# Feed-forward of a fused layer: weights in host order, w1 in four chunk buffers, w2 once per layer

## What was changed

On the host w1, w2 and the parameters are laid out as the kernel uses them: w1 as 22 chunks of [128, 2048] (a and g of 128 hidden units), w2 as one [128, 22 x 1024] block, the parameters as columns. In the last chunk, 42 hidden units wide, a and g lie side by side at columns 0 and 64, and are multiplied together as 106 columns. w2 has one buffer for the whole layer, w1 four chunk buffers; all are loaded by requests at the start of the layer norm and then chunk by chunk as buffers come free. The stage borders within the feed-forward are taken out, all eight PSUM banks are used, and VectorE takes a from its bank, adds the bias and multiplies with gelu(g) in one operation; ScalarE's copy of a is gone.

```diff
             for hh in range(2):
...
-                for pr, (gi, g0, gw, mi, wd, sp) in enumerate(pairs):
...
-                stage_end(k0 + 4 + 2 * hh)
-                w.wait_ge(S["w2a"], 16 * (hx + 1))
-                w.wait_ge(S["w2b"], 32 * (hx + 1))
+                for m in range(NHC):
+                    cn = NHC * hx + m
+                    w.wait_ge(S[f"w1s{cn % 4}"], 16 * (cn // 4 + 1))
+                    w1s = b["w1s"][cn % 4]
+                    for sp in range(2):
+                        pr = 2 * m + sp
+                        if pr >= 4:
+                            w.wait_ge(S["mid"], 44 * hx + pr - 3)
+                        elif hx > 0:
+                            w.wait_ge(S["dn_ev"], 16 * (hx - 1) + 10 + 2 * pr)
+                        for part in range(2 if m < NHC - 1 else 1):
+                            wd = 128 if m < NHC - 1 else 106
+                            for k in range(8):
+                                mm = pe.matmul(
+                                    oct_[2 * (pr % 4) + part][0:wd, :],
+                                    w1s[:, part * 1024 + k * 128:part * 1024 + k * 128 + wd],
+                                    b["hln"][:, k * T + hlo + sp * 512:k * T + hlo + sp * 512 + 512],
+                                    start=(k == 0), stop=(k == 7))
+                        mm.then_inc(S["up"], 1)
+                w.wait_ge(S["w2"], 64 * (l + 1))
                 for g in range(16):
                     sp, m = g // 8, g % 8
-                    w.wait_ge(S["dn_ev"], 16 * hx + g - 3)
+                    if g >= 8:
+                        w.wait_ge(S["dn_ev"], 16 * hx + g - 7)
+                    else:
+                        w.wait_ge(S["mid"], 44 * hx + 40 + g // 2 + 1)
                     for kc in range(NHC):
...
+                        w.wait_ge(S["mid"], 44 * hx + 2 * kc + sp + 1)
+                        mm = pe.matmul(oct_[g % 8],
...
-                stage_end(k0 + 5 + 2 * hh)
+            stage_end(k0 + 4)
...
-                    dve.tensor_tensor(
-                        out=b["mid", hh][0:wd, mcg * 1024 + sp * 512:mcg * 1024 + sp * 512 + 512],
-                        in0=b["asc", hh][0:wd, j * 512:(j + 1) * 512], in1=b["glu", hh][0:wd, :],
-                        op=ALU.mult).then_inc(S["mid"], 1)
+                    dve.scalar_tensor_tensor(
+                        out=b["mid"][0:wd, m * 1024 + sp * 512:m * 1024 + sp * 512 + 512],
+                        in0=oct_[2 * (pr % 4)][0:wd, :], scalar=lt[0:wd, 16 + m:17 + m],
+                        in1=b["glu"][pr % 2][0:wd, :], op0=ALU.add,
+                        op1=ALU.mult).then_inc(S["mid"], 1)
...
             stage_end(k0 + 2)
+            for cn in range(4):
+                pool.dma_start(out=b["w1s"][cn][:, :],
+                               in_=W["w1"][l, cn]).then_inc(S[f"w1s{cn}"], 16)
+            for i, lo in enumerate((0, 6, 12, 17)):
+                hi = (6, 12, 17, 22)[i]
+                pool.dma_start(out=b["w2"][:, lo * 1024:hi * 1024],
+                               in_=W["w2"][l, :, lo * 1024:hi * 1024]).then_inc(S["w2"], 16)
             stage_end(k0 + 3)
...
+            for cn in range(4, 2 * NHC):
+                w.wait_ge(S["up"], 88 * l + 2 * (cn - 4) + 2)
+                pool.dma_start(out=b["w1s"][cn % 4][:, :],
+                               in_=W["w1"][l, cn % NHC]).then_inc(S[f"w1s{cn % 4}"], 16)
+            stage_end(k0 + 4)
```

More of the change, by code:

```diff
@@ L157 @@
     "tp qf kf sc s_max p_exp p_rec p_nrm pt_tr pt_dve pt_act ot_pv ot_ev "
-    "params par_tr par_ev w_wo "
+    "params w_wo "
     "st_sq st_mm st_rows st_rstd st_nmr st_bc st_bce hln "
-    "w1a0 w1a1 w1g0 w1g1 w2a w2b up_a up_g a_ev g_ev mid dn_mm dn_ev "
+    "w1s0 w1s1 w1s2 w1s3 w2 up g_ev mid dn_mm dn_ev "
     "s_ld0 s_ld1 silu sg x_ld0 x_ld1 x_ld2 x_ld3 fin_tr fin_ev o_st0 o_st1 o_st2 o_st3"
@@ L269, in build_program @@
         "wqkv": [2, D, 1536], "q_scale": [2, 64], "k_scale": [2, 64],
-        "wo": [2, 512, D], "ln_g": [2, D], "ln_b": [2, D],
-        "w1": [2, D, 2 * HID], "b1": [2, 2 * HID], "w2": [2, HID, D], "b2": [2, D],
+        "wo": [2, 512, D], "par": [2, 128, 24 + 2 * NHC],
+        "w1": [2, NHC, 128, 2048], "w2": [2, 128, NHC * 1024],
     }
@@ L299, in build_program @@
     qs_t = ar.alloc("qs_t", [128, 128], F32)
-    lt = ar.alloc("lt", [128, 16 + 2 * NHC], F32)
-    b2_t = ar.alloc("b2_t", [128, 8], F32)
+    lt = ar.alloc("lt", [128, 24 + 2 * NHC], F32)
     y = ar.alloc("y", [128, NCH * (T + 1)], F32)
@@ L385, in build_program @@
                                  "cqs", "sqs", "cks", "sks")))
[L386 to L389, removed]
+        ar.free(*b["pn"], *b["pz"], *b["ptf"], b["q_feat"], b["k_feat"], b["v_tok"])
         b["wo"] = ar.alloc(f"wo_sb{l}", [128, 4 * 1024], BF16)
         ar.free(b["wo"], b["o_nrm"])
+        b["w2"] = ar.alloc(f"w2_{l}", [128, NHC * 1024], BF16)
+        b["w1s"] = [ar.alloc(f"w1s{l}{j}", [128, 2048], BF16) for j in range(4)]
         b["hln"] = ar.alloc(f"hln{l}", [128, NCH * T], BF16, side="right")
@@ L397, in build_program @@
         ar.free(b["srow"], b["sqs2"], b["rmr"], b["hsc"])
[L398 to L407, removed]
+        b["mid"] = ar.alloc(f"mid{l}", [128, NHC * 1024], BF16)
+        b["glu"] = [ar.alloc(f"glu{l}{j}", [128, 512], BF16) for j in range(2)]
+        ar.free(b["w2"], *b["w1s"], b["mid"], *b["glu"])
         ar.free(b["hln"])
@@ L419, in build_program @@
     norm_key = [0] * 16 + [1] * 16 + [2] * 32 + [3] * 32
[L420 to L426, removed]
+    oct_ = [P1[:, i * 512:(i + 1) * 512] for i in range(4)] + quad
     def mla_block(ii):
@@ L743, in tensor_program @@
                     mm.then_inc(S["ot_pv"], 1)
[L745 to L757, removed]
+            k0 = 9 + 4 * l
             stage_end(k0 + 1)
@@ L821, in tensor_program @@
+                w.wait_ge(S["w2"], 64 * (l + 1))
                 for g in range(16):
                     sp, m = g // 8, g % 8
-                    w.wait_ge(S["dn_ev"], 16 * hx + g - 3)
+                    if g >= 8:
+                        w.wait_ge(S["dn_ev"], 16 * hx + g - 7)
+                    else:
+                        w.wait_ge(S["mid"], 44 * hx + 40 + g // 2 + 1)
                     for kc in range(NHC):
                         wk = 128 if kc < 21 else 42
[L826 to L830, removed]
+                        w.wait_ge(S["mid"], 44 * hx + 2 * kc + sp + 1)
+                        mm = pe.matmul(oct_[g % 8],
+                                       b["w2"][0:wk, kc * 1024 + m * 128:kc * 1024 + m * 128 + 128],
+                                       b["mid"][0:wk, kc * 1024 + sp * 512:kc * 1024 + sp * 512 + 512],
@@ L1109, in vector_program @@
                         in_=P1[0:64, at:at + 512]).then_inc(S["ot_ev"], 1)
-            k0 = 9 + 7 * l
+            k0 = 9 + 4 * l
             stage_end(k0 + 1)
@@ L1152, in vector_program @@
                 w.wait_ge(S["st_bce"], 4 * (hx + 1))
-                w.wait_ge(S["par_ev"], 5 * (l + 1))
+                w.wait_ge(S["params"], 16 * (l + 1))
                 for c in range(NCH):
@@ L1170, in vector_program @@
                 hlo = hh * 1024
[L1171 to L1174, removed]
-                    w.wait_ge(S["g_ev"], 44 * hx + pr + 1)
-                    dve.tensor_tensor(
-                        out=b["mid", hh][0:wd, mcg * 1024 + sp * 512:mcg * 1024 + sp * 512 + 512],
-                        in0=b["asc", hh][0:wd, j * 512:(j + 1) * 512], in1=b["glu", hh][0:wd, :],
-                        op=ALU.mult).then_inc(S["mid"], 1)
-                stage_end(k0 + 4 + 2 * hh)
+                for pr in range(44):
+                    m, sp = pr // 2, pr % 2
+                    wd = 128 if m < NHC - 1 else 42
+                    w.wait_ge(S["dn_mm"], 16 * hx)
+                    w.wait_ge(S["up"], 44 * hx + pr + 1)
+                    w.wait_ge(S["g_ev"], 44 * hx + pr + 1)
+                    dve.scalar_tensor_tensor(
[3 more added lines that the diff above has]
+                        op1=ALU.mult).then_inc(S["mid"], 1)
                 for g in range(16):
@@ L1184, in vector_program @@
                     dst = ych(m, hlo + sp * 512, 512)
[L1185 to L1188, removed]
+                    b2 = lt[:, 16 + 2 * NHC + m:17 + 2 * NHC + m]
+                    dve.scalar_tensor_tensor(out=dst, in0=oct_[g % 8], scalar=b2, in1=dst,
+                                             op0=ALU.add, op1=ALU.add).then_inc(S["dn_ev"], 1)
+            stage_end(k0 + 4)
         for tt in range(NTT):
@@ L1385, in scalar_program @@
             stage_end(k0 + 3)
+            w.wait_ge(S["params"], 16 * (l + 1))
             for hh in range(2):
                 hx = 2 * l + hh
[L1389 to L1392, removed]
-                    w.wait_ge(S["mid"], 44 * hx + pr - 1)
-                    act.activation(out=b["asc", hh][0:wd, j * 512:(j + 1) * 512],
```

(79 more changed lines are left out.)

## What the kernel has to compute

```python
xn = layernorm(x)                       # x: [8, 2048, 1024], one [2048, 1024] per core
s = latent_attention(xn)                # 16 heads, causal
x_ = xn
for l in range(2):
    h = shift_token(x_)
    q, k, v = split(h @ wqkv[l])        # 8 heads of 64, window 512
    x_ = x_ + local_attention(q, k, v) @ wo[l]
    h = shift_token(x_)
    h = (h - mean(h)) / sqrt(var(h) + 1e-5) * ln_g[l] + ln_b[l]
    a, g = split(h @ w1[l] + b1[l])     # w1: [1024, 5460], a and g 2730 wide
    h = a * gelu(g, exact)
    x_ = x_ + h @ w2[l] + b2[l]         # w2: [2730, 1024]
out = x + s * silu(x_)
```

## Baseline

| what | us |
|---|---|
| median of 3 runs (3880.74 to 3909.91) | 3884.07 |
| the profiled execution: its own time | 3876.76 |
| its span, slowest core (others 3844.3 to 3870.3) | 3874.9 |
| TensorE matmuls busy, of the span | 2753.2 (71%) |
| VectorE, ScalarE, GpSimd busy | 1240.2, 1418.9, 216.6 |
| layer 0: parameters turned by TensorE, from to | 1722.2 to 1731.4 |
| layer 0: feed-forward, first w1 request to next layer | 1917.76 to 2487.07 |
| layer 1: feed-forward, first w1 request to final stage | 3157.34 to 3722.91 |
| layer 0: output product and layer norm | 1741 to 1918 |

### Profiler output for the unedited kernel

How to read it: one execution, slowest core, us unless ns; L and a number is a source line. 1 busy time by engine, 2 the same in 40 slices (tenths; PEclk the granted TensorE clock), 3 DMA queues, 4 the chain that set the end, 5 groups by cost and what they waited for, 6 DMA issues and landing times.

```text
span 3874.9 us, 39324 instructions; the slowest of 8 cores (3844.3 to 3874.9 us)
## 1 busy us (share of the span) xinstructions
PE 2753.2 (71%) x12144; PEld 1179.5 (30%) x12144; DVE 1240.2 (32%) x2606; ACT 1418.9 (37%) x2337; POOL 216.6 (6%) x208
## 2 busy tenths in 40 slices
PE   2475776766677868877297797786887639779742
PEld 1131122222223334442043343333444114334322
DVE  6457730000001754434510110284444431101112
ACT  1102336666662357751032032046774113103110
POOL 0000000000000310000000000040000000000030
PEclk9985887777778955558698898895555969889875
DMA  2401220000003200000173263200000036245134
GB/s 73 76 1 44 75 60 17 24 18 17 25 9 109 34 1 1 1 12 0 30 92 53 39 89 46 55 1 1 1 2 12 0 52 87 36 61 85 29 110 151
DMA packets 117331, 157.41 MB, mean 41 GB/s; under 512 B 31578, under 2 KB 84444, under 8 KB 116106
## 3 DMA queue, kind: packets, MB, share of 16 engines
q0 software_dynamic: 86624, 82.83, 15.1%
q1 hardware_dynamic: 30508, 72.08, 6.0%
HBM read 208.35 MB, written 29.36 MB: 61 GB/s over the span
## 4 chain that ended last, share of the span: by engine, by line
PE 44%; DVE 17%; ACT 13%; issue 11%; DMA 9%; POOLq 3%; POOL 1%; DVEq 1%; SPq 1%; ACTq 0%
PE P L828 8%; PE P L813 7%; PE P L805 7%; ACT pn L1348 5%; DVE misc L1091 4%; PE P L595 4%; PE P L616 4%; PE P L630 2%; POOLq L1417 2%; DMA w1a<-w 2%; ACT ptb L1279 2%; DMA x_ld<-x 2%; PE P L781 2%; PE P L765 2%; DMA w1g<-w 1%
## 5 line engine op out<-in xcount | busy, mean ns | idle before, releaser
L805 PE MATMUL P<-hln,w1a 128*128 128x512 bf16 (+1 forms) x1408 | 339.2, 384 | 155.6 <-DMA w1a<-w 155.6
L1279 ACT ACTIVATE ptb<-P,misc 128x1024 bf16<-128x1024 f32 (+7 forms) x384 | 318.7, 863 | 122.6 <-PE P L595 68.0
L813 PE MATMUL P<-hln,w1g 128*128 128x512 bf16 (+1 forms) x1408 | 333.4, 380 | 8.7 <-DMA w1g<-w 8.7
L1394 ACT ACTIVATE asc<-P,lt 128x512 bf16<-128x512 f32 (+1 forms) x176 | 120.9, 687 | 559.1 <-PE P L805 559.1
L1176 DVE TENSOR_TENSOR mid<-asc,glu 128x512 bf16<-128x512 bf16 (+1 forms) x176 | 74.8, 425 | 651.5 <-ACT glu L1400 651.5
L616 PE MATMUL P<-ptb,v 128*65 128x512 bf16 (+3 forms) x640 | 219.9, 415 | 35.9 <-DVE attnT L1014 35.6
L805 PEld LDWEIGHTS P<-hln,w1a 128*128 128x128 bf16 (+1 forms) x1408 | 138.6, 99 | 328.9 <-issue 167.9
L1014 DVE TENSOR_TENSOR attnT<-P,bcn_sb 64x1024 bf16<-64x1024 f32 x32 | 39.0, 1218 | 621.5 <-ACT bcn_sb L1300 621.5
L595 PE MATMUL P<-qh,kh 96*128 96x512 bf16 (+3 forms) x640 | 205.9, 391 | 36.4 <-ACT ptb L1279 28.9
L828 PE MATMUL P<-mid,w2a 128*128 128x512 bf16 x704 | 170.2, 392 | 86.7 <-POOLq L1417 86.7
L1354 ACT ACTIVATE pz<-pn,misc 128x640 bf16<-128x640 bf16 (+4 forms) x256 | 194.8, 761 | 98.7 <-DVE misc L1094 98.7
(11 more groups left out here) (203 smaller groups left out, 3636.5 us busy)
## 6 DMA issues: line engine op xcount, KB each, us to landing
w1a<-w POOLq DMA_DIRECT2D x16, 1024.0 KB, 11.2
w1g<-w POOLq DMA_DIRECT2D x16, 1024.0 KB, 15.4
w2a<-w POOLq DMA_DIRECT2D x4, 2816.0 KB, 21.4
w2b<-w POOLq DMA_DIRECT2D x4, 2560.0 KB, 18.9
xstage<-x SPq DMA_DIRECT2D x16, 512.0 KB, 3.6
s_scratch<-s_stage SPq DMA_DIRECT2D x32, 256.0 KB, 2.5
s_ld<-s_scratch SPq DMA_DIRECT2D x8, 1024.0 KB, 5.3
x_ld<-x SPq DMA_DIRECT2D x16, 512.0 KB, 4.3
```

Of the source, the lines that this page charges most:

```text
L805: mm = pe.matmul(quad[(2 * pr) % 4][0:wd, :], b["w1a", hh][j][:, k * gw + mi * 128:k * gw + mi * 128 + wd], b["hln"][:, k * T + hlo + sp * ...
L813: mm = pe.matmul(quad[(2 * pr + 1) % 4][0:wd, :], b["w1g", hh][j][:, k * gw + mi * 128:k * gw + mi * 128 + wd], b["hln"][:, k * T + hlo + ...
L1279: act.activation(out=pt_sb[n % 3][:, 0:span], in_=buf[:, 0:span], func=AF.Exp, bias=misc[:, 0:1], scale=MLA_SCALE).then_inc(S["exps"], 1)
```

## Measured

New time over old: 0.9389, so faster.

The changed kernel took 3662.45 us in the median of three runs (3645.48, 3662.45 and 3729.62), against 3884.07 us before: a ratio of 0.9389, 95% interval 0.9285 to 0.9494.

A forecast was written before the change was run, and what follows sets the result against it. It took TensorE as the bound while it works, the rest being waits for weights; 225 us from the feed-forwards plus 16 us from the parameters is 241 us, 3884 - 241 = 3643 us, range 3615 to 3690 us.

The forecast's parts named there:

- The main cause: In each half of the feed-forward: waits for weights (22.2, 22.1 and 19.3 us in layer one's first half) vanish through earlier loading.
- the parameters: Between the layer's start and its attention work: the transposed parameters go, saving about 8 us per layer, 16 us in all.
- the terms of the sum: Savings over both layers: 225 us in the feed-forwards plus 16 us for the parameters, 241 us together.
- the feed-forwards: Feed-forward of each layer: 455 us after the change, from 569.3 and 565.6 us, saving 114 and 111 us.
- the stream's pace: w1 loads in the first product: 512 KB takes about 4 us of the queue, under 6.9 us of matmuls per chunk.
- The forecast's reading: First product: the two evictions per pair run beside 3.5 us of matmuls.
- the second product: Second product of each half: its 352 matmuls were priced at 0.216 us each, like the first product's.
- The danger that was named: Feed-forward matmuls: a third of 4160 at half clock brings back 300 us, about 3943 us; slower by over 1%: chance 0.02.

## Afterwards

### Why the prediction was right

The forecast was 3643 us, 241 us saved; two runs of the changed kernel took 3645.48 and 3662.45 us.

**The main cause was called rightly: TensorE no longer waits for weights that are requested too late.** Before, each half of the tokens began with a wait of 21 to 22 us for w1 and broke off for 18 to 19 us before the second product, for the second part of w2, because those requests were issued only at the borders where the data was needed. The change issues the first ones at the start of the layer norm, 144 us ahead, and later ones while other chunks are multiplied. The feed-forward of layer 0 on core 2, before and after (bounds, us; TensorE's busy us and matmuls; granted clock, DMA share, GB/s):

```profile
1917.76:2487.07 569.31, 471.92 (x2112) 0.91 0.43 60
1905.92:2364.75 458.83, 457.33 (x2080) 1.00 0.26 46
```

TensorE's idle time fell from 97.4 to 1.5 us; 83 us of it had been the four waits. With the requests put back to their old times (w2 then loaded twice per layer), and all else of the change kept, the kernel took 3812.68 us: 167 of the 239 us between 3884.07 and 3645.48 came back, as waits of 20 to 23 us and of 15 us in the chain.

**The smaller terms.** The stage borders alone, three per layer put back between the products with the requests early, cost 23 to 26 us (3668.58 to 3671.32 us). Merging the two 42-wide parts of the last chunk takes 64 matmuls away, an estimated 14 us at 0.216 us each. For the parameters the forecast took 16 us; from the layer's first GpSimd copy to the request of the output weights core 2 went from 479.2 to 474.1 us and from 486.0 to 475.5 us, 15.6 us together; no run put the parameters back alone. With 167 us for the requests these make about 220 us of 239; the rest was not isolated, and the parts need not add up exactly, since a wait at a border hides some of the border's own cost. That the eight PSUM banks and the four chunk buffers were needed is not shown: no run took them back.

**How close it came is in part luck.** On core 2 the terms of the sum measured less than forecast: the feed-forwards fell by 110.5 and 104.7 us where 114 and 111 were forecast, and with the 15.6 us of the parameters that makes 231 us of 241. The core's span fell by 233.2 us. The forecast took its 241 us from 3884 us, while its rows came from an execution with a span of 3874.9 us.

**Two parts of the change gave nothing, with the rest of it in place.** With the weights left in HBM in their given order the kernel took 3641.27 and 3644.41 us: TensorE still never waited for a chunk, and a first product still lasted 150.1 us, though the DMA share in it was 0.75 instead of 0.41. The forecast gave the order no term of its own, and named only the stream's pace, about 4 us a chunk, where one landed 5.8 us after its request. With ScalarE's copy of a put back it took 3644.35 us: ScalarE does two operations of 0.69 us in the 3.46 us of a pair, the 16 matmuls that make a and g for 128 hidden units and 512 tokens. The forecast's reading, that moving both out of PSUM fits beside these matmuls, stands.

The DMA share also answers to a rule of the Trainium skill, "DMA: Bandwidth & Descriptors", section Specifications, that transfers should be at least 512 B for line rate. The trace agrees as far as the given order's pieces (128 columns, 256 B written) took 1.8 times the DMA share for nearly the same GB/s, and shows that this costs no time while the stream is not the bound. Where the limit lies no run here shows.

**The term that was mis-sized: the second product.** The forecast priced all 2080 matmuls of a layer at the 0.216 us of the first product, and came to 455 us per feed-forward; measured were 458.8 and 460.9 us. The second product takes 79.2 us, not 76.0, because each of its 16 groups ends with a matmul of 42 rows, and that costs 0.2 us. With that matmul made 128 rows high it took 75.97 to 75.99 us, and the kernel 3637.49 us. Four products make 13 us, of which the kernel's one time shows 8. The row of before held it, 82.18 us for 352 matmuls; the slow first matmuls account for part of that excess only.

**The danger that was named did not come in the profiled execution.** The forecast's danger was that the clock falls in an unbroken stretch, 300 us if a third of the matmuls ran at half speed; on core 2 it was granted at 0.99 to 1.00, its upper level of 2.4 GHz, through all four products of a layer, 457 us without a gap, while the seven other cores did the same work. The Trainium skill, "TensorE: Matmul & The Clock Gate", section Seeing it yourself, warns of 13/16 of the full clock once three cores of a die run dense matmuls. The trace differs: at that rate the first product would last 148.6 x 16/13 = 183 us, by the page's figure an estimate, and it lasted 148.6 us on core 2. A lower clock can come all the same: in the execution that was traced with the borders put back, core 2 did a first product of layer 1 at 0.84, in 176.2 us (bounds, us; busy us and operations of TensorE, its weight loads, VectorE, ScalarE and GpSimd; TensorE's granted clock, DMA share, GB/s):

```profile
3036.86:3213.10 176.24, 176.21 (x688) 74.20 (x688) 32.27 (x43) 30.82 (x44) 11.11 (x21) 0.84 0.38 62
```

In layer 0 of the same execution that core's first product took 150.15 us. So the forecast was right that the clock could cost time, and nothing here shows when it falls.

**Between 3643 and 3662 us.** In the execution of 3662.45 us the slowest core was core 1, and its output product of the first attention, ahead of all that was changed, ran at a clock of 0.81 and took 67.3 us, where core 2 took 56.8 us. That is 10.5 us of the difference; the rest was not traced to a cause.

### What to carry to other kernels

When TensorE idles in front of weights, look first at when the request can be issued, not at how the weights lie: requesting early, and w2 once per layer, brought 167 us here, the layout none. A border between stages with no load behind it is cheap (six cost 23 to 26 us, some 4 us each); it is dear when a load is requested only behind it. And price each product by its own rows: two products with the same tiles differed by 4% through one short matmul in 22.

### What the runs showed of the hardware that was not expected

A weight load of 42 rows between loads of 128 rows came 0.42 us after the one before, and cost a group 0.2 us; 86 more rows of zeros made it cheaper (75.97 against 79.22 us for 352 matmuls). In the first product a short chunk of 106 columns instead of 128 left no such mark: 688 matmuls took 148.6 us, 0.216 us each.

The clock of two cores, 0 and 1, was pulled to about 0.81 in one dense stretch of the execution profiled after the change, while the other six held the upper level. The stretch on core 1 and on core 2 (bounds, us; busy us and operations of TensorE, its weight loads, VectorE, ScalarE and GpSimd; TensorE's granted clock, DMA share, GB/s):

```profile
1186.00:1253.00 67.00, 67.00 (x256) 27.66 (x256) 11.07 (x16) 8.78 (x15) 0.00 (x0) 0.81 0.34 118
```

```profile
1183.00:1239.00 56.00, 56.00 (x254) 25.07 (x253) 10.38 (x15) 8.19 (x14) 0.00 (x0) 0.98 0.39 132
```

The code and its matmuls are the same on both. What set it off is not shown by these runs.
